# Products of zeros ahead of the first data, and the first two modulation sections as wide products

### Which function is being tuned?

```python
mod = (silu(c) @ wmod).reshape(2, 6, 1, 512)
sa, ca, ga, sb, cb, gb = (mod[:, i] for i in range(6))
ga = (2 * (ga >= 0) - 1) * max(abs(ga), 0.25)      # gb the same way
h = layernorm(x) * (1 + ca) + sa
x = x + ga * attention(h)          # q, k, v projections, compressed keys, window of 128, grouped output
h = layernorm(x) * (1 + cb) + sb
return x + gb * ffn(h)             # quantized gate, up and down
```

### Which lines change?

A run of 56 products of zeros, each of 256 columns, is issued as soon as the buffer of zeros is cleared and before the wait for the condition. Shift and scale are computed by `wide_columns`, which multiplies the same weight blocks with each of the two condition columns repeated 64 times, 128 columns in all, into banks 5 and 6. Both sections now come ahead of the first transposes. The wait for ScalarE's copies moves behind the second chunk's transposes, just ahead of the first key and value products. The two other sections stay at two columns and take the first places of bank 7.

```diff
+WARM = 56
...
         act.wait_ge(mod_mm, 1)
-        act.activation(modT[:, 0:KC], bank[7][:, 0:2 * KC].rearrange("p (k b) -> p k b", b=BATCH),
-                       ACT.Copy).then_inc(mod_done, 1)
-        act.activation(modT[:, KC:2 * KC], bank[7][:, 2 * KC:4 * KC].rearrange("p (k b) -> p k b", b=BATCH),
-                       ACT.Identity, bias=1.0).then_inc(mod_done, 1)
+        act.activation(modT[:, 0:KC], wide_column(bank[5]), ACT.Copy).then_inc(mod_done, 1)
+        act.activation(modT[:, KC:2 * KC], wide_column(bank[6]), ACT.Identity, bias=1.0).then_inc(mod_done, 1)
...
+        def wide_columns(out, section):
+            for q in range(KC):
+                for k in range(KC):
+                    last = pe.matmul(out[:, q * P:(q + 1) * P].rearrange("p (b n) -> p b n", b=BATCH),
+                                     section[:, k, q * P:(q + 1) * P],
+                                     csil[:, k].unsqueeze(2).broadcast_to([P, BATCH, SHARE]),
+                                     start=(k == 0), stop=(k == KC - 1))
+            return last
+
+        pe.wait_ge(zeroed, 1)
+        for n in range(WARM):
+            pe.matmul(bank[7][:, 0:2 * P], zeros[:, 0], zeros[:].rearrange("p a n -> p (a n)"), start=True, stop=True)
         pe.wait_ge(csil_done, 1)
         pe.wait_ge(shift_in, 16)
-        columns(0, first_two[:, 0])
+        wide_columns(bank[5], first_two[:, 0])
+        pe.wait_ge(scale_in, 16)
+        wide_columns(bank[6], first_two[:, 1]).then_inc(mod_mm, 1)
         pe.wait_ge(table_in, 16)
         transpose(0)
-        pe.wait_ge(scale_in, 16)
-        columns(1, first_two[:, 1]).then_inc(mod_mm, 1)
-        pe.wait_ge(mod_done, 2)
         pe.wait_ge(cols_in[0], 16)
-        columns(2, mod_cols[:, 0]).then_inc(cols_mm, 1)
+        columns(0, mod_cols[:, 0]).then_inc(cols_mm, 1)
         query(0)
         transpose(1)
         pe.wait_ge(cols_in[1], 16)
-        columns(3, mod_cols[:, 1]).then_inc(cols_mm, 1)
+        columns(1, mod_cols[:, 1]).then_inc(cols_mm, 1)
+        pe.wait_ge(mod_done, 2)
         key_value(0)
...
+def wide_column(out):
+    return out[:].rearrange("p (k b n) -> p k b n", k=KC, b=BATCH)[:, :, :, 0]
```

More of the change, by code:

```diff
@@ L480, in scalar @@
                 act.wait_ge(cols_mm, 2)
-                act.activation(modT2[:, 0:KC], bank[7][:, 4 * KC:6 * KC].rearrange("p (k b) -> p k b", b=BATCH), ACT.Copy)
-                act.activation(modT2[:, KC:2 * KC], bank[7][:, 6 * KC:8 * KC].rearrange("p (k b) -> p k b", b=BATCH),
+                act.activation(modT2[:, 0:KC], bank[7][:, 0:2 * KC].rearrange("p (k b) -> p k b", b=BATCH), ACT.Copy)
+                act.activation(modT2[:, KC:2 * KC], bank[7][:, 2 * KC:4 * KC].rearrange("p (k b) -> p k b", b=BATCH),
                                ACT.Identity, bias=1.0).then_inc(cols_done, 1)
```

### What does the profiler show before the change?

How to read it: one execution, slowest core, us unless ns; L and a number is a source line. 1 busy time by engine, 2 the same in 40 slices (tenths; PEclk the granted TensorE clock), 3 DMA queues, 4 the chain that set the end, 5 groups by cost and what they waited for, 6 DMA issues and landing times. The chain is left out here.

```text
span 943.7 us, 16643 instructions
## 1 busy us (share of the span) xinstructions
PE 877.7 (93%) x5022; PEld 751.9 (80%) x5022; DVE 661.8 (70%) x1256; ACT 572.9 (61%) x1565; POOL 562.3 (60%) x759
## 2 busy tenths in 40 slices
PE   4988898789999999998999999999789999999996
PEld 4977776578888888887888888888667788888885
DVE  3564569689988999999989998899756343332313
ACT  0455554678888888887888888887455424224221
POOL 0166100779999999998899999998234222222222
PEclk9799899999999999999999999999899999999999
DMA  8667668213224133241251322422170020010101
GB/s 269 217 218 246 222 229 256 82 27 126 66 76 153 56 114 90 76 135 44 65 167 54 128 62 77 156 80 87 45 303 1 1 90 1 25 64 1 45 1 46
DMA packets 64372, 99.18 MB, mean 105 GB/s; under 512 B 15920, under 2 KB 44080, under 8 KB 61360
## 3 DMA queue, kind: packets, MB, share of 16 engines
q1 hardware_dynamic: 52176, 70.55, 23.2%
q10 hardware_dynamic: 12128, 27.71, 8.4%
HBM read 80.55 MB, written 26.35 MB: 113 GB/s over the span
## 5 line engine op out<-in xcount | busy, mean ns | idle before, releaser
L1059 PE MATMUL banks<-fold,aoT 128*128 128x512 f32 x768 | 204.8, 402 | 2.0 <-DVE aoT L1295 2.0
L1886 POOL TENSOR_TENSOR gus<-arena,gus 128x512 fp32r<-128x512 f32 x43 | 64.8, 1508 | 176.9 <-ACT gus L1788 176.9
L1059 PEld LDWEIGHTS banks<-fold,aoT 128*128 128x128 f32 x768 | 136.3, 190 | 25.2 <-DVE aoT L1295 2.4
L1852 DVE SCALAR_TENSOR_TENSOR arena<-banks,sg,arena 128x512 f32<-128x512 f32 x44 | 33.0, 751 | 128.7 <-ACT arena L1783 128.7
L1452 POOL TENSOR_TENSOR both<-pp,kons 64x512 fp32r<-64x512 f32 x64 | 104.2, 1629 | 0.2 <-ACT pp L1210 0.2
L1059 PE MATMUL banks<-k_st,qT 128*128 128x256 f32 (+6 forms) x768 | 103.6, 284 | 0.0
L1783 ACT ACTIVATE arena<-banks,sg 128x512 f32<-128x512 f32 x44 | 30.2, 687 | 119.8 <-PE banks L1742 119.8
L1059 PEld LDWEIGHTS banks<-k_st,qT 128*128 128x128 f32 x768 | 92.8, 191 | 0.5 <-DVE qT L1340 0.5
L1704 PE MATMUL banks<-w_hi,gus 128*128 128x512 f32 x352 | 87.2, 390 | 1.9 <-DVE gus L1857 1.1
L1742 PE MATMUL banks<-hT_even,w_hi 128*128 128x512 f32 x338 | 82.1, 393 | 5.9 <-issue 3.1
L1742 PE MATMUL banks<-hT_odd,w_hi 128*128 128x512 f32 x352 | 83.9, 390 | 0.0
(11 more groups left out here) (200 smaller groups left out, 2049.3 us busy)
## 6 DMA issues: line engine op xcount, KB each, us to landing
arena<-in_wq_blocks ACTq DMA_DIRECT2D x8, 1056.0 KB, 4.8
wq_words<-in_wq_blocks ACTq DMA_DIRECT2D x8, 1056.0 KB, 7.2
w_lo<-wq_words SPq DMA_DIRECT2D x11, 768.0 KB, 9.2
go_raw<-in_w_go SPq DMA_DIRECT2D x16, 512.0 KB, 6.3
k_st<-k_parts SPq DMA_DIRECT2D x32, 192.0 KB, 2.8
arena<-in_L_attn_h SPq DMA_DIRECT2D x32, 128.0 KB, 4.3
comp_raw<-in_w_comp SPq DMA_DIRECT2D x16, 256.0 KB, 4.2
v_st<-v_parts SPq DMA_DIRECT2D x32, 128.0 KB, 2.2
```

The lines of the kernel that those rows point to most:

```text
L1059: last = pe.matmul(out, lhs[a], rhs[b], start=start and q == 0 and u == 0, stop=stop and q == n - 1 and u == 2)
L1852: dve.scalar_tensor_tensor(gu[:, n % 2], GU[2 * (n % 2) + 1][:], sg[:, 1, h:h + 1], gu[:, n % 2], ALU.mult, ALU.mult).then_inc(gued, 1)
L1886: pool.tensor_tensor(gus[:, n % 2, 1], gu[:, n % 2], gus[:, n % 2, 0].bitcast(F32), ALU.subtract).then_inc(gu_lo, 1)
```

### What were the times without the change?

| | us |
|---|---|
| median of 3 executions | 950.86 |
| lowest, highest | 946.28, 951.05 |
| span of the profiled execution | 943.7 |
| TensorE busy | 877.7 (93%) |
| VectorE busy | 661.8 (70%) |
| ScalarE busy | 572.9 (61%) |
| GpSimd busy | 562.3 (60%) |

### What did the forecast say?

TensorE, slowed by a cold clock, was taken to bound the front until about 52 us. Earlier transposes, third section and query products gave up to 9 us, of which 6 to 6.5 came off 950.86: 944.5 us, range 938.5 to 950.

### Did it help?

The edit saved 0.62% of the run time.

The changed kernel takes 942.55 us (median of 16, 937.76 to 946.07) against 947.60 us (median of 16) for the kernel before: ratio 0.9938, 95% interval 0.9918 to 0.9958, about 0.6% faster. The span of the profiled execution went from 943.7 to 941.0 us. TensorE's busy time rose by about 9 us, which is the products of zeros (9.44 us).

What follows compares the result with a forecast made beforehand.

Steps and rivals of the forecast that it cites:

- TensorE sets the pace of the front: Until about 52 us TensorE is nearly always busy and sets the pace; copies and transfers keep up with it.
- given back in later ones: Later chunks, with transfers close to their limit, give back some of the up to 9 us won before the second chunk.
- The zeros fill the idle time and end at 8 to 15 us: In the idle first 14 us, 56 products take 7 to 14 us and delay the first section by 1 us at most.
- The way to lose: Zeros end long before the weights, the clock falls, wide sections take over 7 us each; ends at about 953 us.
- A wide section costs no more than a narrow one, about 3.7 us: Products of 128 columns in shift and scale stay set by their weight loads, about 3.7 us a section.
- The third section saves 3.3 us and the query products 2.4, if the clock holds: Behind shift, scale and transposes, the next section saves 3.3 us and the query products 2.4 us at a held clock.
- this as a doubt: The third section's two-column products may bring the clock down once more; no size given.
- Up to 9 us before the second chunk, 6 to 6.5 us in the end: Gains at the start total up to 9 us before the second chunk; 6 to 6.5 us come off 950.86 us.
- transposes done 4.7 us earlier: Shift and scale end at 21.4 us instead of 28.0, the transposes at 23.3.
- The allowance of some 3 us for losses: Part of the up to 9 us is lost to third-section weight waits, a clock fall and later chunks, leaving 6 to 6.5.

### Why was the prediction right?

The forecast was 944.5 us, 938.5 to 950, most likely faster by over 0.5%. Measured were 942.55 us and a ratio of 0.9938. Part of the closeness is luck: the 944.5 us were worked out from 950.86 us, the median of three executions, by taking off 6 to 6.5 us; over sixteen executions the kernel before has a median of 947.60 us, and the change took off 5.05. The main cause of the gain is the one named, TensorE's rate at the start, but it comes from the 128 columns and not from the zeros, to which the forecast had given that part. With 128 columns in the shift and scale sections as the only change, the kernel ran at 0.9936 of the time before (interval 0.9906 to 0.9967); with the new order alone at 0.9999; with the 56 products of zeros alone at 0.9989. The changed kernel without its zeros ran at 0.9914, no slower than with them.

**TensorE sets the pace of the front: right.** The first key and value products ended at 47.18 us instead of 52.10, and the last products of the front started at 170.24 instead of 175.35. What was won in the first chunk was not given back in later ones, which the forecast had feared. In the execution profiled of the changed kernel with 80 products of zeros 2.7 us more were spent on that way.

**The zeros fill the idle time and end at 8 to 15 us: right, but their use was mis-stated.** They ended at 10.62 us, and the weights came 2.9 us later. The way to lose that was put forward, a fall of the clock in that gap with both wide sections at half rate behind it, half happened: the granted clock was 0.61 from 13 to 16 us, and shift and scale together took 9.01 us. At full rate, with 80 zeros that reached to the data and all sections wide, they took 7.31 us. The wide products brought the rate back up within a few us, which is why the fall cost under 2 us, where that scenario had each section take over 7 us. With 80 products of zeros, which ended 0.5 to 1 us ahead of the data, as its only change, the kernel before ran at 0.9947 and, in a second test, 0.9972.

**A wide section costs no more than a narrow one, about 3.7 us: right.** A wide section at full rate took 3.74 us, where two columns had taken 3.73. That the weight loads set both is the likely reason: those of the wide section kept the loader busy for 3.65 of its 3.74 us.

**The third section saves 3.3 us and the query products 2.4, if the clock holds: mis-sized.** It did not hold. The third section, one of the two for the feed-forward stage, still had two columns; the clock fell inside it, it took 4.65 us, which saves 2.3, and the query products took 5.16 us, which saves 0.3. The forecast had named this as a doubt (that the two-column products might bring the clock down once more) without a price. The key and value products, for which no loss had been forecast, took 7.47 us against 6.00, as the clock fell once more behind the fourth two-column section. With all four sections wide these three took 3.74, 3.17 and 6.00 us and the kernel 938.64 us, ratio 0.9881.

**Up to 9 us before the second chunk, 6 to 6.5 us in the end: the sum is loose, and its end came by other terms.** The three parts as written, transposes done 4.7 us earlier, 3.3 us and 2.4 us, add up to 10.4 us and not to 9. Measured at the end of the first query products were 6.0 us. With all four sections wide they were 8.0 us, and 9.5 us with 80 products of zeros besides, so the sum was there to be had, but not by this change. The allowance of some 3 us for losses met the outcome because the losses in the third section and the query products, of about that size, took the place of the feared ones in the later chunks; the 1.5 us of the key and value products, which the sum did not have, fit the difference between the 6 to 6.5 us and the 5.05 us.

The Trainium skill, page "TensorE: Matmul & The Clock Gate", section "What's actually happening", says that the engine's default is half rate and that activity releases it, with only 1.2 and 2.4 GHz as levels. The trace agrees on the levels: 32 records of two columns took 6.96 us at one and 3.73 at the other, and the granted clock stands at 0.50 or 1.00 in windows without a change. The same page, section "HAM oscillation — how this bites in real kernels", blames idle gaps. The 2.9 us gap behind the zeros is of that kind, though a little shorter than the waits of 3 to 5 us in the page's example. The fall at 27.3 us does not fit: only 0.4 us of idle time lay ahead of that section, and TensorE had been busy with back-to-back two-column products for 2.6 us when the clock fell. With 128 columns in that section and a wait of 1.2 us ahead of it, in the kernel with 80 products of zeros, section and query products kept the full rate (3.84 and 3.01 us).

What stays open: whether the new order or the zeros are worth anything once all sections are wide. The all-wide kernels ran at 0.9860 to 0.9896, with intervals that overlap. Nor is it settled why the kernel before with 56 zeros kept half rate until 44 us in its trace, while without zeros it had full rate near 24 us; the timings, at 0.9989, show no loss. And the fall behind the two-column fourth section came in all five traces with the new order, but in one of five with the old; whether the order has a part in that or only the moment at which the section ran was not tested.

### What carries over to other kernels?

A chain of products with few columns and new weights each time can take TensorE's clock down for the large products behind it, and at half rate it does not bring the clock back. Widen such products by repeating the operand, up to a width that costs no more time (128 columns here), and write the outputs so that they overlap: the whole edit is one product call and needs no new layout. Products of zeros ahead of two-column sections paid here when they ended within 1 us of the first weights (0.9947 and 0.9972); ended 3 to 4 us ahead they showed no gain. The fastest median was that of the kernel with all four sections wide and 80 zeros, 936.99 us; all four wide without zeros gave 939.48 us, and no interval separates the two.

### What did the runs show of the hardware?

A TensorE that is never idle can still lose its clock: from 25 to 28 us in the changed kernel it shows no idle time and works on two-column products alone, and yet the granted clock (the third number from the end) was 0.89 on average there and stood at 0.50 in the window behind.

```profile
25.00:28.00 3.00, 3.00 (x26) 3.00 (x26) 1.51 (x8) 3.00 (x6) 1.21 (x2) 0.89 0.79 230
28.00:31.00 3.00, 2.89 (x11) 2.56 (x11) 3.00 (x6) 2.98 (x4) 0.00 (x0) 0.50 0.92 282
```

How often this happens can be counted over the 14 traces. In five the third section had two columns and began at full rate, and in all five the clock fell in it or within 1 us behind it (in one of them after a wait of 2.11 us ahead of it). Behind the fourth section the key and value products took 7.47 to 7.49 us in six of ten traces with two columns in it, and 6.00 us in the other four. With four wide sections they took 6.00 us in all four traces, and up to their end the clock fell once behind the first weights, after the wait of 2.34 us.

Few columns do not bring the clock back either: in two traces 64 two-column records ran at half rate for 13.79 us. Each rise that the traces show in the first 52 us came during products of 128 columns or more, or less than 1 us behind them. Width is not all there is: from 70 us on the all-wide kernels lose the clock too, as that with 80 zeros does from 72 to 74 and from 96 to 102 us (0.50).

The granted clock of the profile was wrong here ahead of the first change that it showed. From 15 to 20 us of the kernel before it reads 1.00, while each record took 6.96 / 32 = 0.217 us, twice the 0.117 us of the section behind:

```profile
15.00:20.00 5.00, 5.00 (x25) 5.00 (x25) 2.95 (x7) 0.00 (x0) 0.04 (x1) 1.00 1.07 324
```

Products of zeros raise the clock as others do: in the changed kernel 6 or 7 of them ran in each microsecond from 2 to 6 us and 10 or 11 from 7 to 10 us, and the wide products that followed 80 of them without a gap ran at full rate at once, 64 records in 7.31 us.
